# Cross-attention in four layers: value weights and image keys in one operand, key and query rests one step later, and layer 0's last text heads moved beside layer 1

**Profiler page.** One profiled execution on the slowest core, in us unless ns is written; L12 is line 12 of the kernel. 1 busy time (PEld: TensorE's weight loads), 2 busy tenths in 40 slices (PEclk: granted clock), 3 DMA queues, 4 the chain that ended last, 5 costly groups with the idle time before them and its releaser, 6 DMA issues.

```text
span 649.4 us, 12322 instructions
## 1 busy us (share of the span) xinstructions
PE 552.4 (85%) x4116; PEld 361.3 (56%) x4116; DVE 390.0 (60%) x1588; ACT 385.0 (59%) x963; POOL 153.4 (24%) x259
## 2 busy tenths in 40 slices
PE   8276999989989989997677868889899899888884
PEld 4144776667667766765345445445565555554542
DVE  1366555454355445535866899886876878778121
ACT  2124455576567557646755777785755766656661
POOL 6101001100110011002335475740411201112021
PEclk9665899999999999999897999797998999999997
DMA  4957510530360022002205052423624425210000
GB/s 130 236 116 181 128 35 22 127 90 8 69 173 31 9 66 61 9 16 66 47 24 107 9 112 46 97 66 70 132 60 82 108 62 116 70 32 3 26 11 10
DMA packets 61057, 46.43 MB, mean 71 GB/s; under 512 B 4265, under 2 KB 59369, under 8 KB 60997
## 3 DMA queue, kind: packets, MB, share of 16 engines
q1 hardware_dynamic: 58469, 43.62, 29.3%
q10 hardware_dynamic: 2528, 2.04, 1.1%
HBM read 28.03 MB, written 17.61 MB: 70 GB/s over the span
## 4 chain that ended last, share of the span: by engine, by line
PE 60%; DVE 20%; ACT 9%; issue 5%; DMA 4%; POOL 2%; SPq 0%; DVEq 0%; POOLq 0%; ACTq 0%
PE bank L806 21%; DVE negmax L1266 8%; PE bank L814 8%; PE bank L728 5%; PE bank L835 5%; PE bank L776 4%; PE bank L868 4%; PE bank L712 4%; ACT probs L1040 3%; DVE bank L1293 2%; PE bank L783 2%; DMA qstack<-q_dram 2%; DVE bank L1281 2%; DVE rest L1403 2%; PE bank L911 1%
## 5 line engine op out<-in xcount | busy, mean ns | idle before, releaser
L1266 DVE TENSOR_REDUCE negmax<-bank 128x2 f32<-128x154 f32 (+5 forms) x640 | 202.0, 368 | 25.3 <-PE bank L712 24.9
L1040 ACT ACTIVATE probs<-bank 128x512 f32<-128x512 f32 x280 | 153.7, 595 | 53.8 <-PE bank L728 35.8
L806 PE MATMUL bank<-early_late,probs 128*128 128x269 f32 x640 | 167.4, 403 | 9.8 <-DVE parts_out L1304 9.1
L806 PEld LDWEIGHTS bank<-early_late,probs 128*128 128x128 f32 x640 | 116.5, 191 | 45.2 <-DVE parts_out L1304 17.8
L1073 ACT ACTIVATE bank<-bank 128x256 f32<-128x256 f32 x160 | 59.4, 371 | 72.4 <-PE bank L806 71.6
L728 PE MATMUL bank<-qstack,kstack 54*128 54x256 bf16 (+1 forms) x640 | 65.4, 282 | 35.4 <-ACT probs L1040 14.0
L712 PE MATMUL bank<-kstack,qstack 48*128 48x256 bf16 x640 | 67.6, 289 | 16.7 <-DMA qstack<-q_dram 10.7
L728 PEld LDWEIGHTS bank<-qstack,kstack 54*128 54x128 bf16 (+1 forms) x640 | 20.0, 95 | 87.3 <-ACT probs L1040 44.2
L1565 POOL TENSOR_TENSOR early_late<-vals_wide,colscale 128x26 f32<-128x26 f32 x80 | 17.0, 235 | 202.8 <-PE bank L806 201.9
L1304 DVE COPY parts_out<-bank 128x13 f32<-128x13 f32 x160 | 24.3, 166 | 67.1 <-ACT bank L1073 66.5
L1587 POOL TENSOR_TENSOR steered<-steered,semk 128x512 f32<-128x512 f32 x40 | 51.3, 1284 | 53.9 <-ACT steered L1020 53.9
(11 more groups left out here) (117 smaller groups left out, 684.4 us busy)
## 6 DMA issues: line engine op xcount, KB each, us to landing
kstack<-k_dram SPq DMA_DIRECT2D x32, 240.0 KB
qstack<-q_dram SPq DMA_DIRECT2D x32, 240.0 KB, 4.8
k_dram<-ksplit SPq DMA_DIRECT2D x16, 240.0 KB, 3.4
q_dram<-qsplit SPq DMA_DIRECT2D x16, 240.0 KB, 2.4
k_dram<-ksplit SPq DMA_DIRECT2D x16, 160.0 KB, 2.7
q_dram<-qsplit SPq DMA_DIRECT2D x16, 160.0 KB, 2.0
early_late<-in_text SPq DMA_DIRECT2D x4, 512.0 KB
early_late<-in_text SPq DMA_DIRECT2D x4, 496.0 KB
```

The source lines that it names most:

```text
L806: ins = mm(out[:, 0:E + COLS], probs[:, n % 8, c, qt * P:(qt + 1) * P], text[:, batch(s) % 2, n % RING, c, 0:E + COLS], start=(c == 0), st ...
L1040: nc.scalar.activation(probs[:, n % 8].rearrange("p c q -> p (c q)"), source, ACT.Exp, scale=SCALE).then_inc(probs_ready, 1)
L1266: return nc.vector.tensor_reduce(dst[:, :, g:z], src[:, :, lo:hi].rearrange("p s (g k) -> p s g k", g=z - g), AX.X, ALU.max, negate=True)
```

**Old kernel.**

- time, median of 3: 652.47 us
- profiled execution, time / span: 651.21 us / 649.4 us
- TensorE matmul (PE) busy: 552.4 us, 85%
- TensorE weight load (PEld) busy: 361.3 us, 56%
- VectorE (DVE) busy: 390.0 us, 60%
- ScalarE (ACT) busy: 385.0 us, 59%
- GpSimd (POOL) busy: 153.4 us, 24%
- chain that ended last, by engine: PE 60%, DVE 20%, ACT 9%, issue 5%, DMA 4%, POOL 2%

**Computes.**

```python
probs_t = softmax(q @ k_t * scale)                      # 252 text tokens
text_out = probs_t @ v_t
qsem = l2norm(probs_t @ text_ehs)                       # 256 features, per head
sem = qsem @ l2norm(ip_ehs).T                           # 4 image tokens
probs_ip = softmax(q @ k_ip * scale + 0.5 * sem) * spatial_mask
out = (text_out + probs_ip @ v_ip) @ W_out + b_out + x
```

**Modification.**

- The four-column products of the context with its own image keys are no longer matmuls of their own: the image keys of all batches (16 columns) stand beside the text value weights in one operand of 176 columns. The image value weights get a tile of their own.
- From slot 0 on VectorE takes the rest of a K or Q hop one step later; the middle and the low part follow it.
- The last four text heads of layer 0, their squares and their copies run in steps 0 to 4 of slot 4. The banks that they use are given to scores and hops from step 6 of slot 4 on. Two quads of maxima move from the first eight steps of slot 4 into slot 3, which then has seven, two of them in each of the stretches of steps 8 to 11 and 12 to 15.
- The stages of the image softmax, its root and exponential and the WT hop stand about one step later.

```diff
+CV = C + B * NIP0
-FIRST_QUADS = {-2: [[], [], [0], [1], [2]], -1: [[3], [], [], [], []], 0: [[4, 5], [6, 7], [8, 9], [10], [11, 12]]}
+FIRST_QUADS = {-2: [[], [], [0], [1], [2]], -1: [[3], [], [], [], []], 0: [[4, 5], [6, 7], [8, 9], [10], [11, 12]],
+               3: [[23], [24], [25, 26], [27, 28], [29]], 4: [[], [], [30], [31], [32]]}
...
-    return (s - 1, H + h - 4) if s >= 1 and s - 1 not in (B - 1, SLOTS - 1) else None
+    return (s - 1, H + h - 4) if 1 <= s < SLOTS else None
...
-    "text": dict(FULL=[0], PT=[4], K=[2], LATE=[3, 5], SEM=[6], SEMT=[8], V=[11], M=[13], AT=[8], WT=[14], OUT=[16],
+    "text": dict(FULL=[0], PT=[4], K=[2], LATE=[3, 5], SEM=[6], SEMT=[8], V=[11], M=[13], AT=[8], WT=[15], OUT=[16],
...
-IMAGE_DVE = [(4, 1), (5, 0), (7, 0), (7, 1), (8, 0), (8, 1), (9, 0), (11, 0), (11, 1), (12, 0), (12, 1)]
-IP_ROOT, IP_EXP = 6, 10
+IMAGE_DVE = [(4, 1), (5, 0), (8, 1), (9, 0), (9, 1), (10, 0), (10, 1), (12, 0), (12, 1), (13, 0), (13, 1)]
+IP_ROOT, IP_EXP = 7, 11
...
+def parts_at(step):
+
+    return [key for back in (0, 1) if (step - back >= 0) == (back == 1)
+            for key in hops_at(step - back) if key[0] in ("K", "Q")]
+
+FREED = 6
+
+def hop_banks(s, h):
+
+    return [5] if 0 <= s * H + h < B * H + FREED else [5, 6]
+
+def score_banks(s, h):
+
+    return [2, 3, 4] if s < 0 else [2, 3] if s * H + h < B * H + FREED else [2, 3, 7]
...
-                    if l == 0 and part == 1:
-
-                        for c in range(KT):
-                            for e in range(2):
-                                ins = mm(out[:, 2 * C + c * NIP0:2 * C + (c + 1) * NIP0],
-                                         ctxT[:, e, b * T + c * P:b * T + (c + 1) * P],
-                                         ctxT[:, e, (b + 1) * T - NIP0:(b + 1) * T], start=(e == 0), stop=(e == 1))
+                            columns = wv[l][:, g, e, :] if l else wv_keys[:, e, :]
+                            n = columns.shape[1]
+                            ins = mm(out[:, i * n:(i + 1) * n], ctxT[:, e, b * T + c * P:b * T + (c + 1) * P],
+                                     columns, start=(e == 0), stop=(e == 1))
...
-                if s == B - 1:
-                    for h in quad_heads(QUADS - 1):
-                        text_product(s, h)
...
-                    for key in hops_at(s * H + h - 1):
-                        if key[0] in ("K", "Q"):
-                            middle_part(key)
+                    for key in parts_at(s * H + h - 1):
+                        middle_part(key)
...
-                    if 0 <= done[0] and s < B:
+                    if 0 <= done[0] < B:
...
+                    for key in parts_at(s * H + h):
+                        hop(key)
                     for key in keys:
-                        if key[0] != "T":
+                        if key[0] not in ("T", "K", "Q"):
                             hop(key)
...
-                    for key in hops_at(s * H + h - 2):
-                        if key in plan.split:
-                            lower_parts(key)
+                    for key in parts_at(s * H + h - 2):
+                        lower_parts(key)
```

More of the change, by code:

```diff
@@ L169 @@
     "first": dict(K=[2], VW=[6, 10], VIP=[8], V=[11], M=[4, 13], Q=[18]),
-    "text": dict(FULL=[0], PT=[4], K=[2], LATE=[3, 5], SEM=[6], SEMT=[8], V=[11], M=[13], AT=[8], WT=[14], OUT=[16],
+    "text": dict(FULL=[0], PT=[4], K=[2], LATE=[3, 5], SEM=[6], SEMT=[8], V=[11], M=[13], AT=[8], WT=[15], OUT=[16],
                  EARLY=[16, 19], Q=[18]),
-    "after text": dict(FULL=[0], PT=[4], K=[1], LATE=[2, 3], SEM=[6], SEMT=[7], V=[11], M=[14], AT=[9], WT=[14], OUT=[16],
+    "after text": dict(FULL=[0], PT=[4], K=[1], LATE=[2, 3], SEM=[6], SEMT=[7], V=[11], M=[14], AT=[9], WT=[15], OUT=[16],
                        EARLY=[17, 18], Q=[18]),
@@ L300, in __init__ @@
         for s in range(FIRST, LAST + 1):
-            for pos in hops(s):
+            for h, pos in enumerate(hops(s)):
                 for key in pos:
-                    bank = hop_banks(s)[n % len(hop_banks(s))]
+                    bank = hop_banks(s, h)[n % len(hop_banks(s, h))]
                     self.hop[key] = (n, bank, used[bank])
@@ L316, in __init__ @@
                 for unit in score_units(s, h):
-                    banks = score_banks(s)
+                    banks = score_banks(s, h)
                     bank = banks[n % len(banks)]
@@ L374, in program @@
         wk = [sb(f"wk{l}", [P, len(SEGS[l]), 2, C]) for l in range(NL)]
-        wv = [sb(f"wv{l}", [P, len(SEGS[l]), 2, C]) for l in range(NL)]
+        wv = [None] + [sb(f"wv{l}", [P, len(SEGS[l]), 2, C]) for l in range(1, NL)]
+        wvip = sb("wvip", [P, 2, C])
+        wv_keys = sb("wv_keys", [P, 2, CV])
         spatial = sb("spatial", [P, QT])
@@ L861, in long_hop @@
                         if b == 0:
-                            pe.wait_ge(loaded_w[l], 16)
+                            pe.wait_ge(loaded_w[l], 16 if l else 32)
                         begin(key)
@@ L867, in long_hop @@
                         for e in range(2):
-                            ins = mm(out[:, i * C:(i + 1) * C], ctxT[:, e, b * T + c * P:b * T + (c + 1) * P],
-                                     wv[l][:, g, e, :], start=(e == 0), stop=(e == 1))
-                    if l == 0 and part == 1:
-                        for c in range(KT):
-                            for e in range(2):
-                                ins = mm(out[:, 2 * C + c * NIP0:2 * C + (c + 1) * NIP0],
-                                         ctxT[:, e, b * T + c * P:b * T + (c + 1) * P],
-                                         ctxT[:, e, (b + 1) * T - NIP0:(b + 1) * T], start=(e == 0), stop=(e == 1))
+                            columns = wv[l][:, g, e, :] if l else wv_keys[:, e, :]
+                            n = columns.shape[1]
+                            ins = mm(out[:, i * n:(i + 1) * n], ctxT[:, e, b * T + c * P:b * T + (c + 1) * P],
+                                     columns, start=(e == 0), stop=(e == 1))
                 if part == 1:
@@ L920, in hop @@
                 elif kind == "VIP":
-                    pe.wait_ge(loaded_w[0], 16)
+                    pe.wait_ge(loaded_w[0], 32)
                     out = begin(key)
@@ L927, in hop @@
                             ins = mm(out[0:HALF, 2 * half * HALF:2 * (half + 1) * HALF],
-                                     wv[0][:, 1, e, half * HALF:(half + 1) * HALF],
+                                     wvip[:, e, half * HALF:(half + 1) * HALF],
                                      keys.unsqueeze(2).broadcast_to([P, 2, H, NIP0]), start=(e == 0), stop=(e == 1))
@@ L1117, in hop @@
                 elif kind == "V":
-                    act.wait_ge(hop_full, n + 1)
+                    act.wait_ge(hop_full, full_of(key))
                     buf = vals[PATTERN[l]]
@@ L1127, in hop @@
                             act.wait_ge(o_full, quads_done(s - 1))
+                    n = C if l else CV
                     for i, (c, g) in enumerate(v_parts(l)[key[2]]):
@@ L1130, in hop @@
                         ins = copy(buf[:, s % 2, c, :, k:k + D],
-                                   src[:, i * C:(i + 1) * C].rearrange("p (h d) -> p h d", h=H),
+                                   src[:, i * n:i * n + C].rearrange("p (h d) -> p h d", h=H),
                                    segmask[:, PATTERN[l], c, g:g + 1])
@@ L1135, in hop @@
                             ins = copy(buf[:, s % 2, c, :, 9:9 + NIP0],
-                                       src[:, 2 * C + c * NIP0:2 * C + (c + 1) * NIP0].unsqueeze(1)
+                                       src[:, c * CV + C + b * NIP0:c * CV + C + (b + 1) * NIP0].unsqueeze(1)
                                        .broadcast_to([P, H, NIP0]), segmask[:, 0, c, 0:1])
@@ L1188, in _ @@
                         act.dma_start(dst[:], t[name]).then_inc(loaded_const, 16)
-                    act.dma_start(wv[0][:], t["wv0"]).then_inc(loaded_w[0], 16)
+                    act.dma_start(wv_keys[:], t["wv_keys"]).then_inc(loaded_w[0], 16)
+                    act.dma_start(wvip[:], t["wvip"]).then_inc(loaded_w[0], 16)
                 for h, keys in enumerate(hops(s)):
@@ L1225, in _ @@
                     take_out(s, QUADS - 1)
-                if s == B - 1:
-                    for h in quad_heads(QUADS - 1):
-                        square_norm(s, h)
         @block.vector
@@ L1529, in _ @@
                     image_stages(s, h, 1)
-                if s == B - 1:
-                    for h in range(H - 5, H):
-                        copy_text(s, h)
                 if s == 2 * B + 1:
@@ L1612, in _ @@
                         steer(s, h)
+                    for key in parts_at(s * H + h - 2):
+                        lower_parts(key)
                     for key in hops_at(s * H + h - 2):
-                        if key in plan.split:
-                            lower_parts(key)
```

(10 more changed lines are left out.)

**Predicted.** TensorE was taken to set the pace in layer 0's text stretch, idled by its ring of three banks. Gains of 7 + 3 + 3.5 + 1 = 14.5 us took 652.5 to 638 us, range 629 to 647.

**After the run.** Run time went up by 1.6%.

The change took 664.91 us, the median of four runs (659.39 to 673.88); the kernel before took 651.76 us beside it. The ratio is 1.0157, with a 95% interval of 1.0086 to 1.0228; it leaves out the execution of 673.88 us, which ran at a lower granted clock (0.883) than the other three (0.897 to 0.903). The forecast was 638 us.

A forecast was written before the change was run, and what follows sets the result against it.

The forecast's parts named there:

- In layers 1 to 3 the later rest is worth 1 us: Layers 1 to 3: taking the K and Q rest later holds a hop bank longer but avoids a VectorE wait; 1 us gained.
- The text stretch: Layer 0, slots 0 to 3: 7 us from fewer waits through the delay and later image stages, 3 us from wider value matmuls.
- The merged matmuls: Layer 0 value hops: eight narrow matmul records dropped, wider ones a tenth longer; about 0.8 us a hop, 3 us in all.
- Net 3 to 4 us at the layer boundary: Slots 3 and 4: last four text heads moved beside slot 4, two quads of maxima moved into slot 3; 3.5 us in the sum.
- The first half of the sum: First four steps of slot 4 with the last four text heads beside them: about 12 us instead of 14.4.
- The rest of it: Next steps of slot 4, without two quads of maxima: perhaps 2 us gained, with 1.6 us returned to slot 3.
- The rival that was named: Doubled slot 3 maxima and later hop banks (0.7 us in each of 18 hops) end at about 659 us; slower by over 1%: 0.03.
- Its other term: Slot 3: doubled maxima delay the copies that free the banks by 1 us in each of eight steps.

The follow-up runs named there:

- both parts put back: The change with the layer boundary as before and the K and Q rests delayed in the text slots only; 649.46 us, ratio 0.995 to the kernel before.

**Why the prediction was wrong.**

**The main cause.** From slot 4 on (a slot is one batch of one layer, with a step for each of its 20 heads), the change has VectorE take the rest of K and Q one step later, and with it come the middle and low bf16 parts. The parts go to DRAM and come back as the stacks that TensorE reads; the queries are made in step 17 of one slot and first read in step 8 of the next, eleven steps later, and in layer 2 that chain had no slack left. With the parts late and the layer boundary as before, the load of the queries of slot 11 was issued 8.8 us after the high copy instead of 5.0, and TensorE stood still for it for 3.7 us until 475 us. With the boundary at layer 1 put back and the delay kept everywhere the kernel took 665.2 us; with the delay confined to the text slots, otherwise the same, 649.5 us. Restoring only the parts' steps, with the rest still late, gave 654.5 us. In ratios to the kernel before, taken beside each of them, that is 1.0213 with both late, 0.995 with neither and 1.0036 with the rest alone late: the late parts account for 1.8%, some 11 us, and the late rest for 0.9%, some 6 us. Restoring only the rest's step, with the parts still late, left three executions of four at 664 to 665 us and one at 652.0; why that one lost nothing stays open. In the change itself, confining the delay to the text slots brought the ratio to the kernel before from 1.0157 to 1.0043, in medians 664.9 us to 654.0.

**"In layers 1 to 3 the later rest is worth 1 us" was the step that failed.** It weighed a hop bank held longer against a wait of VectorE's that is spared, and both are small: the K hop's waits on the rest were 3.3 us in all, and the kernel that kept them, with the parts in their old steps, was still some 6 us slower than with neither late. So even without the late parts the term was a loss and not a gain, and it left out who reads the result. In layer 0 a slot takes about 59 us and a step 3 us, in layer 2 some 24 to 28 us and a step 1.3, with the same stores and loads to get through. The wait had been in the trace of before already, on the load of the queries of slot 10 (a row of its timeline: start us, us, instruction):

```profile
440.75 0.61 PE L728 MATMUL bank<-qstack,kstack 54*128 54x256 bf16 x4 [1.23 <-DMA qstack<-q_dram]
```

In the change that wait was 1.45 us, and a second one followed on the queries of slot 11:

```profile
473.92 0.61 PE L741 MATMUL bank<-qstack,kstack 54*128 54x256 bf16 x4 [2.68 <-DMA qstack<-q_dram]
```

**The load wait was paid more than once.** During it or right after it the granted clock fell to its 1.2 GHz level: in the change it did so within the 2.7 us wait that ended at 473.9 us and stayed there until 479, and the slot took 27.7 us where it had taken 23.7. The Trainium skill, TensorE: Matmul & The Clock Gate, in Part 1, on the clock gate, has the clock follow how busy the engine has been recently, with a DMA wait as a thing that sets it back; this wait agrees. Most of the loss came in this form: with the boundary as before, the stretch from the output of slot 5 to that of slot 8 took 87.6 us with the delay and 79.0 without, and of these 8.6 us TensorE was idle for 1.5, while the same 690 matmul records were busy for 7.1 us more at a mean clock of 0.88 instead of 0.98. Filler matmuls, added to the change in every fourth step of layers 1 and 2, kept the clock full from 400 to 480 us, and that stretch took 84.5 us instead of 89.6, yet the kernel took 668.8 us in all, with some 25 us of filler work in it by estimate. So the clock carries much of the loss, and what set it off is the delay, as in the three variants whose parts are in their old steps from slot 4 on the stretch took 78.5 to 79.0 us at a clock of 0.98 (in the kernel before, 81.2 us at 0.92). Open is what made the low-clock spell near 415 us last some 13 us in the three kernels without fillers whose parts are late (the change, and two others) and 3 to 7 us in the kernels where they are not: no wait on a load stands right before it. So how the late parts lead to this spell, the longest of the stretch, is not shown.

**The text stretch: right in mechanism.** The forecast was 10 us from fewer waits behind the high copy, the later image stages and the merged value matmuls. The waits of the text matmuls on the copy of 13 columns went from 9.1 to 1.6 us, and the interval between the outputs of slots 0 and 1 from 60.7 to 59.1 us. The merged matmuls were worth what was forecast, some 0.8 us for each value hop: from 60 to 300 us, 24 narrow records of 242 ns on the mean are gone, and 24 others grew from 302 to 317 ns. At the output of slot 1 the change and its variants were 2.9 to 6.7 us ahead; that spread is there already at the output of slot 0 (155.4 to 159.3 us), up to which they issue the same work, so it says nothing of the edits. With only these parts of the change left the whole kernel took 649.5 us, a ratio of 0.995 (0.9913 to 0.9986), so about 3 us of the 10 arrived at the end. In its profiled execution the gain was gone by the output of slot 3 (332.6 us, before 332.3). Between the outputs of slots 1 and 3 the change and every variant took 115.0 to 118.6 us instead of 111.0, the one with the boundary put back too. There the output projection of slot 3 waits for the transposed image weights for 1.9 to 2.3 us, where it had waited 0.7, which fits the edit: the WT hop went from step 14 to 15 and the output projection stayed in step 16. And the low-clock time of 300 to 370 us was 41 to 53 us instead of 20, in all but the kernel with fillers. The image stages were not undone alone, so how much of this is theirs stays open.

**"Net 3 to 4 us at the layer boundary" did not come.** The text tail did go beside slot 4, but with the delay in the text slots only, the moved boundary made 654.0 us against 649.5 without it, a loss of 4.5, and with the delay everywhere no difference is clear of noise (ratios to the kernel before of 1.0157 with it and 1.0213 without). The first half of the sum was near: steps 0 to 3 of slot 4 with the four heads beside them took 13.5 us (284.67 to 298.15), where 12 were expected and tail and steps apart had taken some 14.4; 1.7 us of it is one wait for ScalarE's exponentials of layer 1's full text, which the sum did not have. The rest of it failed. Slot 3 pays for the quads: the stretch between the outputs of slots 1 and 2 took 61.9 us with the two extra quads and 59.7 without. Steps 4 to 7 of slot 4, freed of their maxima, took 8.0 us (298.15 to 306.11) and 8.4 before (306.69 to 315.13), not 2 us less: VectorE's maxima were not all that held them. In the change TensorE waits there for the exponentials, 1.35 us in step 6 and 2.66 in step 10, and the clock is at its low level from 302 to 315 us.

**The rival that was named had the right place and the wrong price.** It had 0.7 us for each of 18 later hops through held banks, 12.6 us. The matmuls waited for the held banks for 3.3 us, and the late rest alone cost some 6 us. Its other term, the doubled maxima of slot 3 at 8 us, measured 2.2 us (61.9 against 59.7). It ended at 659 us, near the 664.9 measured, but without the late loads and the clock, which made the larger part; that it came near is luck.

**What to carry to other kernels.**

When work is put off by "one step", follow its product to the last reader and count the slack in the shortest stage that runs the same code, not in the stage for which the delay was meant; a wait on that product that the trace already shows means that there is none. Confine a reordering to the stage whose trace asked for it: here the same delay spared the text matmuls most of their waits and cost some 16 us outside the text stretch (665.2 against 649.5 us). Where a stage's clock depends on a busy TensorE, a wait is priced by how much longer the stage gets, not by its own length.

**What the hardware showed that was not expected.**

The half-clock level can last long under load: in the change the granted clock stayed at 0.50 from 415 to 428 us, with TensorE busy for the whole of each microsecond from 418 on, while with both parts put back the spell in the same place lasted from 413 to 416 us. There is one trace of each kernel; those of the two other kernels without fillers whose parts are late show the same long spell.

Even the smallest store on the way costs the chain more than a microsecond. With both parts put back, GpSimd was done with the low part at 457.22 + 1.15 = 458.37 us, and the load of the stack was issued at 460.03, 1.7 us later; the profile's list of DMA issues has the stores of the queries by size, with the median time to landing in us:

```profile
q_dram<-qsplit SPq DMA_DIRECT2D x16, 240.0 KB, 2.3
...
q_dram<-qsplit SPq DMA_DIRECT2D x16, 160.0 KB, 2.0
...
q_dram<-qsplit SPq DMA_DIRECT2D x16, 80.0 KB, 1.6
```

Carried back to no bytes at all, these three give an estimate of some 1.2 us that does not depend on the size. The Trainium skill, DMA: Bandwidth & Descriptors, in the section Anatomy of one DMA, puts about 2 us of a transfer issued through GpSimd down to setup and completion whatever its size; these stores are issued by SyncE, and their piece is smaller and of that order.

With the rests late everywhere the way from the low part to the issue of the load took 3.2 us (466.25 to 469.40), which no run here explains.
